# A graph network's last layer: edge attributes mixed in two row halves of TensorE, and eleven sorted edge blocks instead of ten

## The diff under test

Eleven blocks are sorted instead of ten, so the last layer has 143 rounds and 77 items. A quad of slots now lies in a tile of 100 rows once turned, two slots from row 0 and two from row 64, and its mixing is two matmuls of 36 rows and 256 columns into two PSUM banks. An item's attributes lie in 96 rows, three chunks from row 0 and two from row 64, and its factors are two matmuls of 48 rows by 384 columns and 32 rows by 256 columns. The turned attributes share the PSUM bank of the turned slots, with waits to match, and are turned before the sums of a block. The slots of a block come in by two DMAs of pieces of 144 bytes instead of one of whole rows, an item's attributes by two instead of one, and an item's messages are made by two VectorE instructions instead of one. In the sorting, some buffers are shared.

```diff
-SORT_BLOCKS = 10
+SORT_BLOCKS = 11
+SECOND_ROWS = 64
+SLOT_ROWS_TURNED = SECOND_ROWS + 2 * SLOT
+ITEM_CHUNKS = (3, 2)
+ITEM_ROWS = SECOND_ROWS + ITEM_CHUNKS[1] * EDIM
...
+def load_attributes(eng, T, out, g, loaded):
+    rows = T["edge_attr_16"].rearrange("(g p c) k -> g p (c k)", p=P, c=EG)[g]
+    rows = rows if isinstance(g, int) else rows.rearrange("o p n -> (o p) n")
+    first = ITEM_CHUNKS[0] * EDIM
+    eng.dma_start(out[:, 0:first], rows[:, 0:first]).then_inc(loaded, 16)
+    eng.dma_start(out[:, SECOND_ROWS:ITEM_ROWS], rows[:, first:]).then_inc(loaded, 16)
+
+def item_factors(nc, factor, attrT, mix):
+    for half, n in enumerate(ITEM_CHUNKS):
+        rows = slice(half * SECOND_ROWS, half * SECOND_ROWS + n * EDIM)
+        ins = nc.tensor.matmul(factor[0:P, half, 0:n * D], attrT[rows], mix[rows, 0:n, :].rearrange("r c d -> r (c d)"),
+                               start=True, stop=True)
+    return ins
+
+def item_messages(nc, message, gathered, factor):
+    for half, n in enumerate(ITEM_CHUNKS):
+        at = half * ITEM_CHUNKS[0]
+        ins = nc.vector.tensor_tensor(message[:, at:at + n].rearrange("p c d -> p (c d)"),
+                                      gathered[:, at:at + n].rearrange("p c d -> p (c d)"), factor[0:P, half, 0:n * D],
+                                      ALU.mult)
+    return ins
...
-            mixed_ps = e(nc.psum_tensor(unique("mixed_ps"), [FULL, 512], F32))
+            mixed_ps = e(nc.psum_tensor(unique("mixed_ps"), [FULL, 2, 512], F32))
...
-            flat = e(nc.psum_tensor(unique("attr_flipped"), [ROWS16, 512], F32))
+            flat = tr_ps[0:ITEM_ROWS, FULL:FULL + P]
...
-                    sp.dma_start(pay[:, b % 2, :], slots[b].rearrange("r s h w -> r (s h w)")).then_inc(slots_in[b % 2], 16)
+                    for half in range(2):
+                        at = half * SECOND_ROWS
+                        sp.dma_start(pay[:, b % 2, :, at:at + 2 * SLOT], by_half(b)[:, :, half, :]).then_inc(slots_in[b % 2], 16)
...
-                    nc.tensor.transpose(tr_ps[:, 0:FULL], pay[:, b % 2, j * QROWS:(j + 1) * QROWS], ident[:]).then_inc(s_turned, 1)
+                    need(pe, kept, flats[0])
+                    nc.tensor.transpose(tr_ps[:, 0:FULL], pay[:, b % 2, j, 0:QROWS], ident[:]).then_inc(s_turned, 1)
+                    slots_turned[0] = r + 1
...
-                    nc.tensor.matmul(mixed_ps[:], pay_t[:, r % 2, :], quad_mix[:].rearrange("r c d -> r (c d)"), start=True,
-                                     stop=True).then_inc(s_mixed, 1)
+                    for half in range(2):
+                        rows = slice(half * SECOND_ROWS, half * SECOND_ROWS + 2 * SLOT)
+                        ins = nc.tensor.matmul(mixed_ps[:, half, 0:2 * D], pay_t[rows, r % 2, :],
+                                               quad_mix[rows].rearrange("r c d -> r (c d)"), start=True, stop=True)
+                    ins.then_inc(s_mixed, 1)
...
-                    nc.tensor.transpose(flat[:, 0:P], attr[:, g % ATTRS, :], ident[0:P, 0:P]).then_inc(turned, 1)
+                    need(pe, s_kept, 2 * slots_turned[0])
+                    flats[0] = g + 1
+                    nc.tensor.transpose(flat, attr[:, g % ATTRS, :], ident[0:P, 0:P]).then_inc(turned, 1)
...
-                    for h in range(2):
-                        ins = nc.tensor.matmul(factor[0:P, h, 0:HALF], attrT[:, g % 2, :],
-                                               mix[:].rearrange("r c d -> r (c d)")[:, h * HALF:(h + 1) * HALF], start=True,
-                                               stop=True)
+                    ins = item_factors(nc, factor, attrT[:, g % 2, :], mix)
```

More of the change, by code:

```diff
@@ L482, in edge_slots @@
         small = lambda name: e(nc.sbuf_tensor(unique(name), [P, SORT_BLOCKS, COLS], F32))
-        sort_src, sort_lo, sort_hi, sort_dst, rank, deep, slot_block = [
-            small(n) for n in ("sort_src", "sort_lo", "sort_hi", "sort_dst", "rank", "deep", "slot_block")]
-        slot_block_i = e(nc.sbuf_tensor(unique("slot_block_i"), [P, SORT_BLOCKS, COLS], I32))
+        sort_src, sort_hi, sort_dst, rank = [small(n) for n in ("sort_src", "sort_hi", "sort_dst", "rank")]
+        deep, slot_block = sort_src, sort_hi
+        slot_block_i = rank[:].bitcast(I32)
         list_of = e(nc.sbuf_tensor(unique("list_of"), [P, SORT_BLOCKS, COLS], BF16))
         list_of2 = e(nc.sbuf_tensor(unique("list_of2"), [P, SORT_BLOCKS, COLS, 2], BF16))
-        each_list_i = e(nc.sbuf_tensor(unique("each_list_i"), [P, LISTS, COLS], I32))
+        each_list_i = outside[:, 0:LISTS * COLS].bitcast(I32).rearrange("p (s c) -> p s c", c=COLS)
         each_list = e(nc.sbuf_tensor(unique("each_list"), [P, LISTS, COLS], BF16))
@@ L498, in edge_slots @@
         worst = e(nc.sbuf_tensor(unique("worst"), [P, 2], F32))
-        nothing = e(nc.sbuf_tensor(unique("nothing"), [FULL, LISTS * 2 * SLOT], F32))
+        nothing = e(nc.sbuf_tensor(unique("nothing"), [FULL, LISTS * SLOT], F32))
         spread_ps = e(nc.psum_tensor(unique("spread_ps"), [P, SORT_BLOCKS], F32))
@@ L530, in _ @@
             for b in range(SORT_BLOCKS):
-                sp.dma_start(slots[b].rearrange("r s h w -> r (s h w)"), nothing[:]).then_inc(sort["emptied"], 16)
+                sp.dma_start(slots[b].rearrange("r (a s) h w -> r a (s h w)", a=2), nothing[:].unsqueeze(1)
+                             .broadcast_to([FULL, 2, LISTS * SLOT])).then_inc(sort["emptied"], 16)
         @block.gpsimd
@@ L538, in _ @@
             nc.gpsimd.iota(steps_i[:], [[1, FULL]], base=0, channel_multiplier=0).then_inc(pool_ready, 1)
[L539 removed]
+            nc.gpsimd.iota(each_list_i, [[1, LISTS], [0, COLS]], base=0, channel_multiplier=0).then_inc(pool_ready, 1)
             nc.gpsimd.memset(above[:], 1.0).then_inc(pool_ready, 1)
@@ L546, in _ @@
             nc.gpsimd.tensor_copy(same16[:], ident[0:P, 0:P]).then_inc(pool_ready, 1)
-            nc.gpsimd.iota(slot_block_i[:], [[FULL * LISTS * 2, SORT_BLOCKS], [0, COLS]], base=0,
+            nc.gpsimd.iota(slot_block_i, [[FULL * LISTS * 2, SORT_BLOCKS], [0, COLS]], base=0,
                            channel_multiplier=0).then_inc(pool_ready, 1)
@@ L572, in _ @@
             dve.wait_ge(pool_ready, 3)
-            link(nc.vector.tensor_copy(each_list[:], each_list_i[:]))
+            link(nc.vector.tensor_copy(each_list[:], each_list_i))
             nc.vector.tensor_tensor(in_list[:], list_of[:].unsqueeze(2).broadcast_to([P, SORT_BLOCKS, LISTS, COLS]),
@@ L625, in _ @@
             dve.wait_ge(pool_ready, 8)
-            nc.vector.tensor_copy(slot_block[:], slot_block_i[:])
+            link(nc.vector.tensor_copy(slot_block[:], slot_block_i))
             link(nc.vector.tensor_reduce(worst[:, 0:1], rank_ps[:].rearrange("p b c -> p (b c)"), axis=AX.X, op=ALU.max))
@@ L1501, in fetch_last_layer @@
             sp.dma_start(out[:, GATHERED:, :], T[name][SORTED:].rearrange("(g p c) -> p g c", p=P, c=EG)).then_inc(last["in"], 16)
[L1502 to L1505, removed]
+    for half, n in enumerate(ITEM_CHUNKS):
+        for k in range(n):
+            at = half * SECOND_ROWS + k * EDIM
+            sp.dma_start(last["mix"][at:at + EDIM, k, :], T["L3_gnn_edge_w"]).then_inc(last["in"], 16)
+    for half in range(2):
+        for k in range(2):
+            at = half * SECOND_ROWS + k * SLOT
+            sp.dma_start(last["quad_mix"][at:at + EDIM, k, :], T["L3_gnn_edge_w"]).then_inc(last["in"], 16)
 LAST_LOADS = 3 + EG + 4
@@ L2068, in general_edges @@
         hot = e(nc.sbuf_tensor(unique("tile_hot"), [P, EG, P], F32))
-        flat = e(nc.psum_tensor(unique("attr_flipped"), [EG * EDIM, P], F32))
+        flat = e(nc.psum_tensor(unique("attr_flipped"), [ITEM_ROWS, 512], F32))
         factor = e(nc.psum_tensor(unique("factor"), [P, 2, 512], F32))
-        sums = e(nc.psum_tensor(unique("sums"), [D, P], F32))
+        sums = e(nc.psum_tensor(unique("sums"), [D, 512], F32))
         attr_loaded = e(nc.semaphore(unique("attr_loaded")))
@@ L2085, in _ @@
                 def _(sp):
-                    attributes = T["edge_attr_16"].rearrange("(g p c) k -> g p (c k)", p=P, c=EG)
                     with sp.Fori(0, EGROUPS) as g:
                         sp.wait_ge(reduced, g + 1)
-                        sp.dma_start(attr[:, 0, :], attributes[bass.ds(g, 1)].rearrange("o p n -> (o p) n")).then_inc(attr_loaded, 16)
+                        load_attributes(sp, T, attr[:, 0, :], bass.ds(g, 1), attr_loaded)
                 @block.gpsimd
@@ L2106, in group @@
                     def group(g, first=False, last=False):
-                        pe.wait_ge(attr_loaded, g * 16 + 16)
-                        nc.tensor.transpose(flat[:], attr[:, 0, :], ident[0:P, 0:P]).then_inc(turned, 1)
+                        pe.wait_ge(attr_loaded, g * 32 + 32)
+                        nc.tensor.transpose(flat[:, 0:P], attr[:, 0, :], ident[0:P, 0:P]).then_inc(turned, 1)
                         pe.wait_ge(kept, g + 1)
```

(55 more changed lines are left out.)

22 lines of the change are left out of this document (7 added, 15 removed).

## What the kernel has to compute

```python
src, dst = (edge_index[0], edge_index[1])
xw = x @ W                       # 3125 x 128
ew = edge_attr @ edge_w          # 103125 x 16 @ 16 x 128
msg = xw[src] * ew
out = jax.ops.segment_sum(msg, dst, num_segments=x.shape[0])
out = out + b
```

## Where the time went without the edit

| what | value |
|---|---|
| median of 3 runs | 2905.91 us (2904.34 to 2911.7) |
| profiled execution, its own time | 2909.24 us |
| span of its profile | 2907.5 us |
| TensorE matmul busy | 2341.1 us, 81% |
| VectorE busy | 1924.2 us, 66% |
| ScalarE busy | 1302.4 us, 45% |
| GpSimd busy | 1962.8 us, 68% |
| mean granted TensorE clock | 0.902 of full |

### Its profile

The page is one execution under the profiler, slowest core; times in us unless marked ns, Lnnn a source line. Parts: engine busy times, 40 slices in busy tenths (PEclk is TensorE's granted clock), DMA queues, the critical chain, the costliest instruction groups (busy, mean ns, idle before and its releaser), DMA issues. The chain is left out here.

```text
span 2907.5 us, 63995 instructions
## 1 busy us (share of the span) xinstructions
PE 2341.1 (81%) x22192; PEld 1716.7 (59%) x22192; DVE 1924.2 (66%) x3807; ACT 1302.4 (45%) x2282; POOL 1962.8 (68%) x1608
## 2 busy tenths in 40 slices
PE   3677777775965787877788788788996999999998
PEld 2466676673433555555555556534555887777776
DVE  7999999994346777777777777401115665655654
ACT  0376666663026777777777777100003222222221
POOL 2278878822409878888887886377722878887885
PEclk7699988986976989899989999899996999999998
DMA  6266666667811111111111112898881222222223
GB/s 83 87 174 183 178 195 172 180 188 187 201 46 52 46 39 45 45 45 44 45 42 42 45 44 17 192 217 166 177 194 48 57 56 55 57 55 63 56 50 61
DMA packets 219179, 285.62 MB, mean 98 GB/s; under 512 B 130300, under 2 KB 163971, under 8 KB 215736
## 3 DMA queue, kind: packets, MB, share of 16 engines
q1 hardware_dynamic: 170268, 246.53, 33.7%
q0 software_dynamic: 48720, 36.84, 6.3%
HBM read 171.50 MB, written 112.09 MB: 98 GB/s over the span
## 5 line engine op out<-in xcount | busy, mean ns | idle before, releaser
L388 POOL DMA_INDIRECT scratch_slots<-sort_pay,sort_slot x400 | 610.0, 1525 | 182.3 <-issue 181.4
L1838 POOL TENSOR_TENSOR score<-score,rise 125x500 f32<-125x500 f32 (+1 forms) x609 | 671.9, 1140 | 48.6 <-DVE peaks L1774 44.5
L2373 POOL DMA_INDIRECT gathered_rows<-scratch_projected,src_i x425 | 523.1, 1231 | 150.4 <-issue 128.9
L1774 DVE CUSTOM_DVE_ANT_0 score<-raw,log_in 125x500 f32<-125x500 f32 (+1 forms) x609 | 354.8, 619 | 159.8 <-PE raw L1659 98.9
L1721 ACT ACTIVATE rise<-raw 125x1000 f32<-125x1000 f32 (+1 forms) x350 | 314.4, 917 | 170.3 <-DVE peaks L1774 84.1
L1674 PE MATMUL probsT<-ident,score 125*125 125x125 f32 x2175 | 360.4, 296 | 29.1 <-ACT score L1730 13.5
L1674 PEld LDWEIGHTS probsT<-ident,score 125*125 125x125 f32 x2175 | 300.6, 202 | 107.3 <-DVE weighed L1795 66.7
L860 PE MATMUL built<-pair_weight,hot 125*128 125x125 bf16 x3750 | 269.9, 239 | 104.6 <-DVE pair_weight L807 104.4
L860 PEld LDWEIGHTS built<-pair_weight,hot 125*128 125x128 bf16 x3750 | 247.6, 109 | 120.5 <-DVE pair_weight L807 120.4
L807 DVE TENSOR_TENSOR pair_weight<-hot,w_parts 125x3840 bf16<-125x3840 bf16 x125 | 270.4, 2164 | 17.2
L1659 PE MATMUL raw<-QT,key 32*125 32x500 f32 (+1 forms) x1400 | 203.9, 653 | 94.3 <-DVE peaks L1774 91.2
(11 more groups left out here) (305 smaller groups left out, 4187.9 us busy)
## 6 DMA issues: line engine op xcount, KB each, us to landing
weights_in<-scratch_weightsT SPq DMA_DIRECT2D x50, 1093.8 KB
scratch_weightsT<-wT SPq DMA_DIRECT2D x25, 1367.2 KB
scratch_logs<-log SPq DMA_DIRECT2D x75, 437.5 KB
log_in<-scratch_logs SPq DMA_DIRECT2D x150, 218.8 KB
counts_in<-scratch_counts SPq DMA_DIRECT2D x25, 683.6 KB
scratch_counts<-cc SPq DMA_DIRECT2D x24, 683.6 KB
gathered_rows<-scratch_projected,src_i POOLq DMA_INDIRECT x425, 3.4
scratch_slots<-sort_pay,sort_slot POOLq DMA_INDIRECT x400
```

Source lines behind the costliest of these rows:

```text
L388: nc.gpsimd.indirect_dma_start(rows, bass.IndirectOffsetOnAxis(ap=sort["slot"][:, b, c:c + 1], axis=0), pay[:, c, :], None).then_inc(sort[ ...
L1774: nc.vector.tensor_tensor_reduce(out=score[u][h][:, at:at + w], in0=raw[:, h, 0:w], in1=log_in[:, at:at + w], scale=1.0, scalar=-3e38, op0 ...
L1838: nc.gpsimd.tensor_tensor(score[u][h][:, at:at + w], score[u][h][:, at:at + w], rise[:, b, h, 0:w], ALU.add).then_inc(added, 1)
L2373: nc.gpsimd.indirect_dma_start(gathered[:, g % GATHERS, k, :], None, projected, bass.IndirectOffsetOnAxis(ap=src_i[:, FIRST + g, k:k + 1], ...
```

## On the chip

Change in run time: +0.74%.

The changed kernel takes 2926.79 us, median of 10 runs (2918.36 to 2932.76), against 2903.94 us before (10 runs, 2899.38 to 2911.7): a ratio of 1.0074, 95% interval 1.0057 to 1.0091, so about 21.5 us slower.

A forecast was written before the change was run, and what follows sets the result against it. GpSimd's gathers in the last layer were taken to bound the kernel, before and after. 2906 us less 61 for gathers, plus 14 for scatter overrun, 4 for stall and 4 for sorting, gave 2867 us, range 2852 to 2887.

The forecast's parts named there:

- GpSimd's 425 gathers in the last layer, at 1.534 us each, set the pace before: Last layer before the change: GpSimd's 425 gathers, 523.1 us plus 128.9 us idle for issue, take 652 us without a pause.
- 40 gathers fewer save 61 us, 1.534 us each: Last layer: the eleventh block takes eight items away, so 61 us less, leaving 591 us for 385 gathers.
- Row halves run side by side, since four matmuls of 32 rows and 500 columns did: TensorE: four such matmuls took 1.12 us, like one mixing's 1.08 us over 512 columns, so halves should run together too.
- 0.43 us off each mixing and each item's factors, in proportion to the columns: Last layer, TensorE: mixings last 256 columns instead of 512, factors 384 instead of 640; 130 and 85 times, 92 us saved.
- TensorE under 585 us, so GpSimd stays the limit: Last layer: after 92 us saved and about 20 given back by thirteen more rounds, TensorE needs less than the gathers' 591 us.
- The splits relieve TensorE: Last layer: splitting mixings and factors into halves saves TensorE 92 us, so that it keeps up with fewer gathers.
- 18 us ahead of the last layer, 14 by the overrun of the scatters and 4 by the sorting: Weighted layers: a fifth block's scatters end about 2203 us, past 2189.8 us, adding 14 us; sorting one more block adds 4.
- The late start of TensorE by 15 to 20 us, and 4 us of stall: Start of last layer: slots in 144-byte pieces delay TensorE; GpSimd's five items of buffers, 38 us, hide all but 4 us.
- The way to the other side: halves one after the other, 635 us, 2912 us: Last layer: TensorE needs about 635 us with its late start, gathers wait, kernel ends about 2912 us; slower given 0.04.

## Looking back

### Why the prediction was wrong

**The main cause.** The forecast gain was in the last layer, where 40 gathers fewer should have brought 61 us. That stage became 4.4 us shorter, because TensorE took over as its limit, while the eleventh sorted block cost about 22 us ahead of it. TensorE became the limit because the two matmuls of an item's factors, over 48 and over 32 rows, do not run side by side: they hold TensorE for 1.46 us where the unsplit ones held it for 1.08 us. Padding the 32 rows to 36 with zeros, and nothing else, brought the factors to 0.84 us, the last layer from 656.8 to 617.3 us, and the kernel to 0.9894 of the time before (0.9878 to 0.9911), from 1.0074. That is about 52 us, of which the last layers of the two profiles show 39.5 us; the other 13 us or so are not placed.

Point by point:

- *GpSimd's 425 gathers in the last layer, at 1.534 us each, set the pace before.* Right. With ten blocks and both splits in place the kernel took 1.0011 of the time before (0.9993 to 1.0030): a TensorE with other work changed nothing, as the gathers took as long.
- *40 gathers fewer save 61 us, 1.534 us each.* Too much even where GpSimd is the limit. With the factors padded it hardly waited, 0.9 us, and its 385 gathers took 606 us, not 591 us, as one took 1.27 us in the mean and not 1.23 us; the last layer then lost 43.9 us (661.2 to 617.3 us). Some 40 of the gathers took 1.7 us or more in that profile; why stays open.
- *Row halves run side by side, since four matmuls of 32 rows and 500 columns did.* This is the step that failed: what four groups of 32 rows each did was carried over to 48 rows beside 32. It held for the mixing, 36 beside 36 rows: 0.91 us became 0.63 us. It did not hold for the factors, 48 beside 32 rows. Over 48 beside 36 rows they took 0.84 us, and over 32 beside 32 rows, leaving a chunk out, 0.84 us again, so neither the 32 rows nor unequal heights as such nor the unequal columns were to blame, but 48 beside 32. In the trace of the changed kernel the second half's weight loads begin 0.55 us after the first's have ended; in the two kernels with 0.84 us all four loads come as one run. The Trainium skill, in TensorEngine Tiling (Array Packing), Tiling Modes, lists tiles of 64 and of 32 rows as different configurations, and says under Key Properties: "Changing tiling mode (not just tile) drains the TensorE". Read so that a half of 48 or 36 rows needs the first and one of 32 rows fits the second, that rule keeps 48 and 32 rows apart and the other pairs together; the trace agrees, with 1.46 us against 0.84 us. Only the heights 32, 36 and 48 were run.
- *0.43 us off each mixing and each item's factors, in proportion to the columns.* Too much even where the halves run together. A pair then costs what its longer half costs alone: 384 columns beside 256 took 0.84 us, and the 384 columns alone 0.83 us in the changed kernel. But half the columns are not half the time. The mixing fell by 0.28 us, and the spreading of sources ahead of it holds TensorE for 0.31 us instead of 0.22 us, so a round gained 0.19 us (3.12 to 2.93 us). The padded factors gained 0.24 us (1.08 to 0.84 us). By the Trainium skill, TensorEngine Tiling (Array Packing), Key Properties, each way between whole and split matmuls would be a drain too; 0.09 us more before a mixing is in the trace, but its cause is not isolated.
- *TensorE under 585 us, so GpSimd stays the limit.* Wrong by the two points above: 143 rounds of 2.93 us and 77 items of 2.80 us are 635 us, more than the gathers' 591 us of the forecast and 606 us of the padded kernel. GpSimd then waited 39.2 us for TensorE and VectorE to free its buffers. With the factors padded an item is 2.17 us (5.10 us for a round with one, less 2.93 us), the sum 586 us, under the gathers' 606 us.
- *The splits relieve TensorE.* As built they did not. Eleven blocks with nothing split took 0.9981 of the time before (0.9963 to 0.9999) and 632.8 us in the last layer. So the split as built made the kernel slower than the eleventh block alone did.
- *18 us ahead of the last layer, 14 by the overrun of the scatters and 4 by the sorting.* The total came near, but in part by luck, since its make-up is not borne out. The eleventh block sorted and scattered but not read made the old kernel slower by a ratio of 1.0076 (1.0043 to 1.0109), about 22 us. The profiles place at most half of it. From the first weights of the weighted layers to the first gather the six kernels with eleven blocks took 391.7 to 395.1 us and the two with ten 385.1 and 385.4 us: 6 to 10 us in the place of 14. From the first transpose of the sorted windows to the adjacency's first matmul it was 37.5 or 37.6 us against 36.4 or 36.5 us: 1.1 us that can be put down to sorting. In the changed kernel the former was 6.6 us: 6.6 us in the second pass over the weights, 1.7 us more of waiting at the stage's end and 0.5 us elsewhere, less 2.2 us in the first pass. Placing the block in the adjacency instead gave a ratio of 1.0069, no gain; the second pass became 6.7 us shorter again, but the adjacency 4.9 us and the first pass 10.6 us longer.
- *The late start of TensorE by 15 to 20 us, and 4 us of stall.* Mis-sized. TensorE waited 9.1 us for its first slots, where it waited 7.2 us before, and the first item's factors came 17.3 us after the first gather, where they came after 16.0 us. Slots in pieces of 144 bytes cost hardly anything.
- *The way to the other side: halves one after the other, 635 us, 2912 us.* This is in essence what happened, to the factors and not to the mixings. It was named and given too small a chance. That 635 us stand in the forecast and in the sum above is luck: the forecast's held a late start of 15 to 20 us that did not come, and the stage itself took 656.8 us.

Adding up: about 22 us for the eleventh block ahead of the last layer, less 4.4 us in it, are about 18 us; the timed difference is 21.5 us.

What stays open: where most of the eleventh block's 22 us lie. The timed differences less those of the last layer leave some 13 us for it with the padded factors, 23 us with nothing split and 26 us in the changed kernel, an estimate that sets medians against single profiles. The attention, which was not changed, took 922.9 and 916.2 us in the two kernels with ten blocks and 924.0 to 955.5 us in the six with eleven, from the first to the last start of its scores; in the longest, that of the padded kernel, the granted clock there was 0.87, against 0.90 before. Whether the eleventh block has a part in that was not tested.

### What to carry to other kernels

Matmuls put in separate row groups to run side by side must suit each other in height: 48 rows beside 32 ran one after the other and cost more than the matmuls they replaced, while 48 beside 36, 36 beside 36 and 32 beside 32 ran together, so that four rows of zeros mended it. Read concurrency from the distance between starts and from the gap between weight loads, and take it over from another place in a trace only if the shapes are paired alike. When work is moved from one engine to another to relieve the limit, price the receiving engine by its intervals per round and per item (here 635 us for TensorE against some 600 us of gathers) before counting the relief.

### What the runs showed of the hardware

- Two float32 matmuls over 36 and 36 rows, 48 and 36 rows, or 32 and 32 rows, from rows 0 and 64 and into two PSUM banks, ran side by side: 0.63 us for 256 columns each, 0.84 us for 384 and 256. Over 48 and 32 rows they took 1.46 us, 0.83 us and 0.63 us one after the other.
- A pair side by side cost what its longer half cost alone (0.84 us, where the 384 columns alone took 0.83 us, and 0.63 us, where 256 columns alone took 0.63 us). But fewer columns saved less than their share: 640 columns over 80 rows took 1.08 us and 512 over 72 rows 0.91 us.
- Loading a block's slots in pieces of 144 bytes instead of whole rows held the first transpose back by only 1.9 us more (4.4 against 2.5 us after the first gather).
- An indirect gather of 125 rows cost GpSimd 1.20 us in the median, with 0.3 us of issue between two; its mean was 1.23 us before and 1.27 us in the padded kernel. The scatters took 1.18 us in the median in the weighted layers, but 1.99 us in the median where they ran beside the adjacency.
